# Six load buffers for the block inputs, a last product cut in halves, and a reordered start

**Profile.** The page is one execution under the profiler, slowest core; times in us unless marked ns, Lnnn a source line. Parts: engine busy times, 40 slices in busy tenths (PEclk is TensorE's granted clock), DMA queues, the critical chain, the costliest instruction groups (busy, mean ns, idle before and its releaser), DMA issues.

```text
span 1439.9 us, 26214 instructions; the slowest of 8 cores (1429.7 to 1439.9 us)
## 1 busy us (share of the span) xinstructions
PE 1420.2 (99%) x10610; PEld 970.0 (67%) x10610; DVE 692.8 (48%) x989; ACT 335.0 (23%) x435; POOL 192.9 (13%) x241
## 2 busy tenths in 40 slices
PE   8999999999999999999999999999999999999998
PEld 5454444456666677888547888646888745888843
DVE  6662333354334423666424757423666613565613
ACT  5772111212121211223101323101222301232201
POOL 2894000012112120000011000012000002000002
PEclk9999999999999999999999999999999999999999
DMA  6747887378758988655778455769555679545544
GB/s 194 217 172 193 230 218 192 121 181 189 170 126 210 230 221 267 211 151 158 249 210 272 148 151 157 248 193 266 157 148 151 195 219 282 176 148 152 157 132 146
DMA packets 116441, 273.82 MB, mean 190 GB/s; under 512 B 42593, under 2 KB 53089, under 8 KB 112994
## 3 DMA queue, kind: packets, MB, share of 16 engines
q1 hardware_dynamic: 91634, 187.99, 44.2%
q0 software_dynamic: 16720, 74.72, 19.8%
q10 hardware_dynamic: 7968, 9.44, 2.3%
HBM read 218.24 MB, written 64.49 MB: 196 GB/s over the span
## 4 chain that ended last, share of the span: by engine, by line
PE 87%; DMA 6%; DVE 3%; issue 2%; ACT 1%; POOL 1%; DVEq 0%; ACTq 0%; POOLq 0%; SPq 0%
PE ps L237 87%; DMA sx<-x 5%; DMA wst_scr<-tb 1%; PE ps L360 1%; DVE fh L228 0%; POOL sx L89 0%; POOL out L89 0%; DVE d_s L228 0%; DVE st L323 0%; DVE xnT_lo L228 0%; DVE st L324 0%; DMA ring<-wst_scr 0%; ACT xnsc L349 0%; POOL wst_scr L89 0%; DVE d_g L228 0%
## 5 line engine op out<-in xcount | busy, mean ns | idle before, releaser
L237 PE MATMUL ps<-xs,ring 128*128 128x256 f16 x5376 | 591.2, 273 | 5.6 <-DVE g_s L228 4.9
L237 PEld LDWEIGHTS ps<-xs,ring 128*128 128x128 f16 x5376 | 527.5, 98 | 69.6 <-issue 6.5
L237 PE MATMUL ps<-ring,hA_hi 128*128 128x512 f16 x672 | 254.7, 379 | 0.0
L237 PE MATMUL ps<-ring,hA_lo 128*128 128x512 f16 x672 | 254.7, 379 | 0.0
L237 PEld LDWEIGHTS ps<-ring,hA_lo 128*128 128x128 f16 x672 | 65.8, 98 | 79.0
L237 PEld LDWEIGHTS ps<-ring,hA_hi 128*128 128x128 f16 x672 | 65.8, 98 | 78.7
L237 PE MATMUL ps<-xnT_hi,wqh 128*128 128x512 f16 x256 | 97.0, 379 | 0.0
L237 PE MATMUL ps<-xnT_lo,wqh 128*128 128x512 f16 x256 | 97.0, 379 | 0.0
L237 PE MATMUL ps<-xnT_hi,wql 128*128 128x512 f16 x256 | 97.0, 379 | 0.0
L228 DVE TENSOR_TENSOR hA_lo<-fh,hA_hi 128x1536 f16<-128x1536 f32 (+1 forms) x48 | 95.1, 2015 | 1.8 <-ACT hA_hi L223 1.8
L223 ACT ACTIVATE hA_hi<-fh 128x1536 f16<-128x1536 f32 (+1 forms) x48 | 81.3, 1693 | 51.1 <-DVE fh L228 51.1
(11 more groups left out here) (122 smaller groups left out, 1617.1 us busy)
## 6 DMA issues: line engine op xcount, KB each, us to landing
ring<-wst_scr SPq DMA_DIRECT2D x252, 512.0 KB, 3.7
pb<-wprep POOLq DMA_DIRECT2D x18, 1024.0 KB, 9.8
xs<-xs_scr POOLq DMA_DIRECT2D x7, 1792.0 KB, 15.2
wst_scr<-tb POOLq DMA_DIRECT2D x40, 256.0 KB, 7.2
xs_scr<-s_sp SPq DMA_DIRECT2D x16, 512.0 KB, 4.9
wst_scr<-tb SPq DMA_DIRECT2D x32, 256.0 KB, 7.9
sscr<-stl SPq DMA_DIRECT2D x16, 512.0 KB, 2.8
sx<-sscr POOLq DMA_DIRECT2D x32, 256.0 KB, 5.7
```

Source lines behind the costliest of these rows:

```text
L237: return k.op("te", lambda e: e.matmul(out, lhsT, rhs, start=start, stop=stop, skip_group_check=shared), inc=inc)
```

**Starting point.**

| what | before |
|---|---|
| profiled execution, its own time | 1441.5 us |
| span of its slowest core (core 3) | 1439.9 us |
| spans of the eight cores | 1429.7, 1433.4, 1434.8, 1439.9, 1432.8, 1437.8, 1434.5, 1430.8 us |
| PE, DVE, ACT, POOL busy | 99%, 48%, 23%, 13% |
| chain that ended last | PE 87%, DMA 6%, DVE 3% |
| 256 column products (x5376), busy | 591.2 us |
| 512 column products of `down` (two groups of x672), busy | 254.7 us each |
| HBM traffic | 196 GB/s over the span |

**Reference program.**

```python
# per core: x [2048, 1024]; w_qkv [1536, 1024]; w_gate, w_up [3072, 1024]; w_down [1024, 3072]
xn = layernorm(x)
q, k, v = split(xn @ w_qkv.T, 3)                     # 512 wide each
attn = softmax(causal(q @ k.T * 512 ** -0.5))
s = (attn @ v) @ w_out.T + b_out
h = silu(xn @ (w_gate / 127).T) * (xn @ (w_up / 127).T)
g = silu(h @ (w_down / 127).T)
out = x + s * g
```

**Modification.**

- Start: 22 more products of zeros follow the first transposes on TensorE. The second quarter of the value weights is rounded by ScalarE and no longer by VectorE. The statistics of the fourth pair of row tiles (`ln_sums(3, h)`) come earlier in VectorE's order and their square roots earlier in ScalarE's.
- Block inputs: `sx` has six buffers instead of two. The four new ones lie over memory that is idle in `down` (`b_bc`; `g_s1` and `g_s15`; `g_u2` and `g_c11`; `u_s15` and `u_u2`). The loads of blocks 3, 4 and 5 of each tb are issued after its last cell and behind the `xs` loads, and the first cell of the next tb waits for their use.
- End: in the last tb, the right half of products 1 and 2 of the second row tile goes to bank 3 in place of its own bank, and the last product is computed, put through silu, multiplied, added and stored in two parts of 256 columns.

The start, from the diff:

```diff
@@ -281,8 +283,12 @@
     t_rows = k.dma("sy", brow, brow_d.ap(), "dC2")
     t_zero = k.op("ve", lambda e: e.memset(warm_pe, 0.0))
     k.wait("te", t_zero)
-    for _ in range(100):
-        mm(bank(0)[:, 0:128], warm_pe, warm_pe, True, True, shared=True)
+
+    def zeros(n):
+        for _ in range(n):
+            mm(bank(0)[:, 0:128], warm_pe, warm_pe, True, True, shared=True)
+
+    zeros(100)
     t_ones = k.op("ve", lambda e: e.memset(ones1, 1.0))
     t_eps = k.op("ve", lambda e: e.memset(epsb, EPS))
     k.wait("se", t_eps)
@@ -316,18 +322,27 @@
     ln_std = {}
     ln_inv = {}
 
-    def ln_stats(z, h):
+    ln_agg = {}
+
+    def ln_sums(z, h):
         s = 2 * (z % 2) + h
         src = xt[z % 2][:, h]
         k.wait("ve", x_tok[z, h])
         k.op("ve", lambda e: e.bn_stats(st12[:, s, 0:6], src[:, 0:512]))
         t = k.op("ve", lambda e: e.bn_stats(st12[:, s, 6:12], src[:, 512:1024]))
         k.wait("ve", t)
-        t = k.op("ve", lambda e: e.bn_aggr(mv[:, s], st12[:, s]))
-        k.wait("se", t)
+        ln_agg[z, h] = k.op("ve", lambda e: e.bn_aggr(mv[:, s], st12[:, s]))
+
+    def ln_root(z, h):
+        s = 2 * (z % 2) + h
+        k.wait("se", ln_agg[z, h])
         if z >= 2:
             k.wait("se", ln_inv[z - 2, h])
         ln_std[z, h] = k.op("se", lambda e: e.activation(stdv[:, s:s + 1], mv[:, s, 1:2], AF.Sqrt, bias=epsb))
+
+    def ln_stats(z, h):
+        ln_sums(z, h)
+        ln_root(z, h)
 
     def ln_factors(z, h):
         s = 2 * (z % 2) + h
@@ -449,16 +464,17 @@
     ln_factors(0, 0)
     ln_apply(0, 0)
     turn_rows(0, 0)
+    zeros(22)
     ln_stats(0, 1)
     ln_factors(0, 1)
     wv_round("ve", 0)
     evac_act(0, 0)
     ln_apply(0, 1)
+    wv_round("se", 1)
     evac_ve(0, 0)
     wv_rest(0)
     v_part(0, 2, (0,))
     turn_rows(0, 1)
-    wv_round("ve", 1)
     evac_act(0, 1)
     wv_round("se", 2)
     wv_rest(1)
@@ -502,15 +518,18 @@
     ln_apply(2, 0)
     x_load(4, 0)
     ln_factors(2, 1)
+    ln_sums(3, 0)
     v_evac(0, 1, 3, vt[1])
+    ln_sums(3, 1)
     ln_apply(2, 1)
     x_load(4, 1)
+    ln_root(3, 0)
+
     def catch_up():
 
+        ln_root(3, 1)
         keep_odd(1)
         sums(1)
-        for h in range(2):
-            ln_stats(3, h)
         sums_split(0)
         for h in range(2):
             ln_factors(3, h)
```

The block inputs and the end:

```diff
@@ -197,7 +197,9 @@
     u_u2 = place("u_u2", [128, 512], F32, at=at(182))
     d_s1 = [place(f"d_s1{i}", [128, 512], F32, at=at(184 + 2 * i)) for i in range(2)]
     d_g = [place(f"d_g{i}", [128, 512], F32, at=at(188 + 2 * i)) for i in range(2)]
-    sx = [place(f"sx{i}", [128, 2, 512], F32, at=at(192 + 4 * i)) for i in range(2)]
+
+    sx = [place(f"sx{i}", [128, 2, 512], F32, at=o)
+          for i, o in enumerate((at(192), at(196), bbc_off, at(86), at(90), at(180)))]
     d_u2 = [fh[:, 3], fh[:, 4]]
     d_s15 = [fh[:, 5], fh[:, 6]]
 
@@ -977,10 +996,10 @@
                     k.wait("se", t, prev.get("s3"))
                     free[3] = tk["s1u"] = copy("se", u_s1, a)
                 elif pr == 6:
-                    k.wait("ve", t, tk["s1u"])
+                    k.wait("ve", t, tk["s1u"], prev.get("u"))
                     free[4] = tk["u2u"] = tt(u_u2, b, u_s1, ALU.add)
                 elif pr == 5:
-                    k.wait("ve", t, tk["s1u"])
+                    k.wait("ve", t, tk["s1u"], prev.get("u"))
                     free[5] = tk["s15u"] = tt(u_s15, g, u_s1, ALU.add)
                 elif pr == 2:
                     k.wait("ve", t, tk["sg11"], prev.get("ha"), prev.get("la"))
@@ -1017,33 +1036,53 @@
             for j in range(2):
                 all_blk.append((2 * tb + j + 8 * ha, hb))
 
-    def sx_load(n):
+    SXB = (0, 1, 2, 3, 4, 5, 0, 1)
+
+    def sx_load(n, *waits):
         if n >= len(all_blk):
             return
         ti, hb = all_blk[n]
-        if n >= 2:
-            k.wait("gp", sx_use[n - 2])
-        k.wait("gp", *s_all)
-        k.dma("gp", sx[n % 2][:, 0], s_q[ti, hb], f"dL{n % 2}")
-        sx_tok[n] = k.dma("gp", sx[n % 2][:, 1], x_q[ti, hb], f"dL{n % 2}")
+        b = SXB[n % 8]
+        k.wait("gp", *s_all, *waits)
+        k.dma("gp", sx[b][:, 0], s_q[ti, hb], f"dL{b}")
+        sx_tok[n] = k.dma("gp", sx[b][:, 1], x_q[ti, hb], f"dL{b}")
 
     s_all = (k.tok("dS0"), k.tok("dS1"))
-    sx_load(0)
-    sx_load(1)
+    for n in range(3):
+        sx_load(n)
 
     def finish_block(buf, t_g):
         n = blk_no[0]
         blk_no[0] += 1
         ti, hb = all_blk[n]
         k.wait("ve", t_g, sx_tok[n])
-        t = tt(buf, buf, sx[n % 2][:, 0], ALU.mult)
+        s, xr = sx[SXB[n % 8]][:, 0], sx[SXB[n % 8]][:, 1]
+        t = tt(buf, buf, s, ALU.mult)
         k.wait("ve", t)
-        sx_use[n] = t = tt(buf, buf, sx[n % 2][:, 1], ALU.add)
+        sx_use[n] = t = tt(buf, buf, xr, ALU.add)
         eng = "sy" if n >= len(all_blk) - 2 else "gp"
         k.wait(eng, t)
         o_tok[n] = k.dma(eng, o_q[ti, hb], buf, f"dE{n % 2}" if eng == "sy" else f"dO{n % 8}")
-        sx_load(n + 2)
+
+        if n % 8 not in (3, 4, 5):
+            sx_load(n + {0: 6, 1: 6, 2: 8, 6: 2, 7: 2}[n % 8], sx_use[n])
         return o_tok[n]
+
+    CH = (slice(0, 256), slice(256, 512))
+
+    def finish_half(buf, b, cs, t, earlier):
+
+        n = len(all_blk) - 1
+        ti, hb = all_blk[n]
+        k.wait("se", t, earlier)
+        x = k.op("se", lambda e: e.activation(buf[:, cs], b, AF.Silu, scale=SC))
+        k.wait("ve", x, sx_tok[n])
+        b_sx = sx[SXB[n % 8]]
+        t = tt(buf[:, cs], buf[:, cs], b_sx[:, 0, cs], ALU.mult)
+        k.wait("ve", t)
+        t = tt(buf[:, cs], buf[:, cs], b_sx[:, 1, cs], ALU.add)
+        k.wait("sy", t)
+        k.dma("sy", o_q[ti, hb][:, cs], buf[:, cs], f"dE{n % 2}")
 
     SC = C127SQ / SH
 
@@ -1056,32 +1095,45 @@
             c = LEFT[pr]
             split = tb == NTB - 1 and idx == len(DOWN_STEPS) - 1
             ts = [None, None]
+            t_part = []
             first_slot = slot_no[0]
             slot_no[0] += NCELL
-            for js in ((0,), (1,)) if split else ((0, 1),):
+            outs = [(j, banks[j], slice(0, 512)) for j in range(2)]
+            if tb == NTB - 1 and pr in (1, 2):
+                outs = [outs[0], (1, banks[1], CH[0]), (1, 3, CH[1])]
+            for part in [[x] for x in outs] if split else [outs]:
                 for u in range(NCELL):
                     n, s = divmod(first_slot + u, 2)
-                    k.wait("te", ring_tok[n], *(free[banks[j]] for j in js), h_ready[(u, "a" if c < 3 else "s")])
+                    k.wait("te", ring_tok[n], *(free[ob] for _, ob, _ in part), h_ready[(u, "a" if c < 3 else "s")])
                     for hp in range(2):
                         w = ring[n % RING][:, s, hp * 512:(hp + 1) * 512]
-                        for j in js:
+                        for j, ob, cs in part:
                             for hl in range(2):
                                 first = fresh and u == 0 and hp == 0 and hl == 0
                                 fin = u == NCELL - 1 and hp == 1 and hl == 1
                                 last = hl == 1 and hp == 1
-                                ts[j] = mm(bank(banks[j]), hA[hl][:, c, 2 * u + hp, j * 128:(j + 1) * 128], w,
+                                ts[j] = mm(bank(ob)[:, 0:cs.stop - cs.start],
+                                           hA[hl][:, c, 2 * u + hp, j * 128:(j + 1) * 128], w[:, cs],
                                            first, fin, inc=last, shared=True)
-                    if s == 1 and js[-1] == 1:
+                    if s == 1 and part[-1] == outs[-1]:
                         ring_use[n] = ts[1]
                         ring_load(n + RING)
                     if idx == 0 and u in tail:
                         for fn in tail[u]:
                             fn()
+                t_part.append(ts[part[-1][0]])
             done = []
             for j in range(2):
                 b = bank(banks[j])
                 t = ts[j]
-                if pr == 1:
+                if pr == 1 and len(outs) > 2 and j == 1:
+                    k.wait("se", t, d_busy.get(("s1", j)))
+                    for _, ob, cs in outs[1:]:
+                        free[ob] = tk["s1", j] = copy("se", d_s1[j][:, cs], bank(ob)[:, 0:256])
+                elif split and j == 1:
+                    for (_, ob, cs), th in zip(outs[1:], t_part[1:]):
+                        finish_half(d_g[j], bank(ob)[:, 0:256], cs, th, d_busy.get(("g", j)))
+                elif pr == 1:
                     k.wait("se", t, d_busy.get(("s1", j)))
                     free[banks[j]] = tk["s1", j] = copy("se", d_s1[j], b)
                 elif pr == 6:
@@ -1115,6 +1167,10 @@
     for tb in range(NTB):
         tail = {}
         prev = {}
+        if tb:
+            n = 8 * (tb - 1)
+            prev = {"c21g": sx_use[n + 3], "h22": sx_use[n + 3], "h12": sx_use[n + 4], "h21": sx_use[n + 4],
+                    "u": sx_use[n + 5]}
         for c in range(NCELL):
```

(4 more changed lines are left out.)

**After the run.** About level: a run takes 0.34% less time than it did.

The changed kernel took 1435.08 us beside 1440.07 us of the kernel before in the same comparison: ratio 0.9966, 95% interval 0.9954 to 0.9978, so 4.9 us less (3.2 to 6.6). It is faster, by less than half a per cent. Of the forecast fall of 7.35 us two thirds came. In some executions the cores of one die ran at a lower clock and took longer; the ratios and means leave these executions out.

What follows compares the result with a forecast made beforehand. TensorE was taken as the bound. Gains of 4.2 us on every core and 9.1 on core 3 put the slowest span at about 1430.6 or 1430.8 us; forecast 1431.0 us, range 1427.0 to 1435.0.

Steps and rivals of the forecast that it cites:

- the start: Before the first q product: a full clock gives back 1.2 us, and two shorter waits for `xnT_lo` 1.8 us.
- a full clock behind the zero products: PE worked from 14 to 18 us at granted clock 0.65; full clock returns up to 1.4 us, 1.2 counted.
- two waits that the fourth pair's statistics had caused: At the start, waits for `xnT_lo` of 1.39 and 0.87 us; 1.8 us counted as gain.
- the end: Behind the last product: halves without the late load's wait end at 1435.2 instead of 1436.5; 1.2 us net gain.
- the late load: At the end, a late load held the two last VectorE operations (1.49 us) until 1435.00; that wait should go.
- The waits between two passes of the feed-forward part (tb): Between two tb, PE waited 4.9 us in two waits on core 3; early loads of blocks 3 to 5 remove them.
- The slowest core after: Span of the new slowest core: 1434.8 - 4.2, about 1430.6 us, or core 3 at 1430.8.
- The forecast way to slower: In `down`, early `sx` loads delay the weights; PE waits some 3 us in each of four, 12 in all: 1443 us.

**Why the prediction was wrong.**

**The main cause of the measured fall is the start, as forecast.** The prediction counted 3.0 us there: 1.2 for a full clock behind the zero products and 1.8 for two waits that the fourth pair's statistics had caused. The first q product came 3.2 us earlier on the mean of the cores (116.3 to 113.1). With the start's changes alone the kernel took 1435.15 us, ratio 0.9980, so 2.9 of the 4.9 us; that is already the time of the whole change (1435.08), beside a kernel before that was 2 us faster in that comparison. Taking the zeros out of the changed kernel cost 1.0 us of this stretch, putting the statistics back cost 2.1. What ScalarE's rounding of the second quarter brings by itself was not tried; of the 3.2 us 0.1 is left for it, less than the 0.5 by which kernels with the same start differ.

**The step that failed is the end.** The prediction counted a gain of 1.2 us: 0.15 + 0.35 + 0.1 + 0.8 = 1.4 us from the end of the last product to VectorE's last result, with the last product in halves and no late load. The measured end as built is a loss of 0.75 us, and those 1.4 us were 2.9. As a price list this was right: VectorE's two half operations took 0.96 us and the silu 0.38. It left out which other work stands in VectorE's order between the last half and the last store. The last block of the first row tile, ready since 1422.6 us on core 5, was called behind both halves; its 1.5 us of multiply and add ran from 1428.5, and its store came last. With that one block called first, the stretch from the last product's start to the end fell from 7.0 to 5.3 us on every core and the kernel took 1430.95 us, ratio 0.9951. That this is just the forecast 1431.0 is in part luck: it is the median of few executions, whose slowest cores lay only 2.2 us above their mean core. With the end undone altogether the stretch was 6.65 us, and the one before it 0.4 shorter, without the 48 additional small products. So the end as built cost 0.75 us and, called in the other order, brings 1.0 against the old end: close to the 1.2 of the forecast. The code showed it beforehand: `finish_half` is called inside the loop over row tiles, `finish_block` behind it. The other part of the step, the late load, was worth nothing: with the six buffers alone the last stretch was 6.7 us, as on core 3 before. The Trainium skill, in "PSUM — Partial Sum Buffer", section "Engine vs sequencer instructions", says that the queues of ScalarE, VectorE and GpSimdE are strictly first in, first out; the 2.9 us in which VectorE sat idle while a ready block stood behind the half it waited for agree.

**The waits between two passes of the feed-forward part (tb) were found, but priced too low, and they fall on few cores.** The prediction gave core 3 a gain of 4.9 us there, the sum of two waits. Core 3's stretch of feed-forward products fell from 885.1 us to 876.9, and it is 876.5 on all cores with the six buffers alone. That is 8.6 us, 3.7 more than the waits. Core 5's wait of 2.7 us made its stretch 4.4 us longer than 876.5 (the granted clock was 0.79 from 780 to 788 us). Behind both waits of core 3 the granted clock was low. Core 3 of the kernel before by stretch:

```profile
1004.00:1007.00 3.00, 3.00 (x18) 2.21 (x16) 0.69 (x1) 0.63 (x1) 0.00 (x0) 0.55 0.81 186
...
1224.00:1229.00 5.00, 4.04 (x22) 3.03 (x23) 2.43 (x5) 0.00 (x0) 1.60 (x3) 0.66 0.92 284
```

PE works through all of 1004 to 1007 us at 0.55, close to the lower of its two levels, 1.2 GHz. The Trainium skill, "TensorE: Matmul & The Clock Gate", section "What's actually happening", says that a monitor "sets K/N based on how busy the PE has been recently", where K of every N clock pulses reach the engine; the low clock behind waits of 2.9 and 2.0 us agrees. In the two profiled executions with two buffers, 2 of 16 cores had such waits of more than 0.8 us, and the buffers alone gave a ratio of 0.9990, which doesn't exclude zero.

**The slowest core after was guessed too fast.** The prediction took 1434.8 us (core 2), the third slowest before, and subtracted what every core gains: 1430.6. The slowest was core 5 with 1433.7. Its end grew by 0.3 us instead of shrinking by 1.2, its first q product was late for its kind (114.8 us, the mean was 113.1), and it met one wait that the change doesn't touch, 2.2 us for the first weights of the ring, with a low clock behind it:

```profile
548.00:552.00 4.00, 3.83 (x21) 2.89 (x22) 0.00 (x0) 0.60 (x1) 0.00 (x0) 0.60 0.97 347
```

Over twelve executions of the changed kernel the mean core spanned 1429.3 us and the slowest 1433.3 on the mean. That distance of 4 us is nearly as large as the whole gain, and another core is the slowest from one execution to the next. On core 5 it is made of a late start (1.7 us), a longer second stretch (1.1, with the wait for the ring in it) and the low clock in the third (1.4).

**The forecast way to slower did not happen.** It had the early loads delay the weights in `down` by 3 us each time. With the six buffers alone the feed-forward stretch was 876.5 us on every core, as on the best cores before.

What stays open: the mean core gained 4.8 us by the spans of the two profiled executions and 3.5 by those of all (1432.8 us, from the later comparison, to 1429.3), and the parts one by one (3.2 for the start, 0.7 for the buffers, whose mean core spanned 1432.1 us over all executions, minus 0.75 for the halves) add up to 3.2, at the edge of the measured interval. The kernel before took 1440.07 us beside the changed kernel and 1437.98 beside the experiments, so part of the 4.9 us may be how often its cores met the waits between two tb in that comparison. The changed kernel itself was not run beside the experiments.

**What to carry to other kernels.**

When the last product is cut to shorten the end, write down the order of the calls on the engine that finishes the blocks and look for any other ready block that now stands behind the last piece; here one such block of 1.5 us turned a gain of 1.0 us into a loss of 0.75. Price a TensorE wait with the low clock that may follow it (1.7 to 1.9 us each between two tb here), and read in the trace whether it did. With eight cores, forecast the slowest by all cores that come near it: take each one's own waits, and ask which of them the change leaves alone. Try each part of a change alone: here the gain of the start hid the loss of the end.

**What the runs showed of the hardware.**

- The granted clock of TensorE fell behind short idle times. At the start PE was busy for 1.60 of the 4 us from 10 to 14 us on core 1 without the zero products, and the next 4 us ran at 0.67; with 22 products of zeros, busy for 2.92 of these 4 us, the clock stayed at 1.00. Products of zeros can thus keep it at full. In the profiled executions of the five kernels with the zeros no core of 40 had a low clock between 10 and 20 us; in the three without them (before, six buffers alone, no zeros) 19 of 24 had.
- Two waits of 2.9 and 2.0 us between two tb cost 8.6 us in all: about 1.85 us each came on top, with the low clock behind them. Not every such wait has this price. Over the profiled executions of all eight kernels twelve waits for the first weights of the ring were of 2.0 us or more. The clock fell behind all three of 2.7 to 3.3 us and behind three of the nine of 2.0 to 2.4 us.
- Products of 256 columns in place of half as many of 512 cost little: 96 for 48 lengthened the stretch by 0.4 us (876.9 us against 876.5).
